# One order for every half-step of the first attention, with weighing a step behind, on eight cores

## The chip, the cores and the metric

One Trainium2 chip, all eight cores. The batch has eight items of 512 tokens by 256 channels, and each core works one item through the whole program; no core waits for another. The metric is the device time of the slowest core, in microseconds (us).

## What is computed

`x + attention part` and then `+ routed part`. Only the first piece is touched by the change: the attention inside `_L0_cond_ref`, 16 heads of 16 channels over 512 tokens, with a softmax over all tokens.

```python
def _attention(x, Wq, Wk, Wv, Wo):
    q = (x @ Wq.T).reshape(B, L, H, dh)
    k = (x @ Wk.T).reshape(B, L, H, dh)
    v = (x @ Wv.T).reshape(B, L, H, dh)
    attn = jnp.einsum('blhd,bmhd->bhlm', q, k) / scale
    p = jax.nn.softmax(attn, axis=-1)
    o = jnp.einsum('bhlm,bmhd->blhd', p, v).reshape(B, L, D)
    return o @ Wo.T
```

After it come a gated feed-forward layer, a second attention of local and linear heads, a rotation, and a routed layer with gathered tokens. They follow one another on each core.

## The kernel before

The program is written by hand for each engine: PE (TensorE), DVE (VectorE), ACT (ScalarE), POOL (GpSimd) and SP (SyncE) each run their list in the written order, and semaphores join the lists. An instruction that waits holds up all that stands behind it on its engine.

The first attention is computed twice over, in two forms that run side by side.

- **Maxima.** `scores(u)` (line 652) is one matmul of 64 rows by 512 columns: 128 query tokens of one head against all 512 keys. There are 64 units u, four tiles of queries for each of 16 heads. DVE takes the maximum of each unit (line 1102, a TENSOR_REDUCE of 128x512) into `mtok`. Three PSUM banks go round among the units, so `scores(u)` waits for the reduce of three units before. When a group of four heads has its 16 columns, `maxima(g)` on PE (line 663) turns them into rows, `maxima_row(g)` on ACT (line 434; for the last group DVE, line 1107) copies the rows to `mrow`, and SP sends them by two DMAs (line 304) into a spare row of `stack_q`. `maxima(g)` takes a place in the ring of banks: the unit three behind it (units 37 and 53 for groups 1 and 2) waits until the row is copied.
- **Weights.** `scores_less_max(h)` (line 678) gives, keys on rows, the scores with the maximum already subtracted by that spare row: a pair of matmuls per half-step h, 32 half-steps in all. Two half-steps make a step: one tile of 128 keys and one group of four heads; four steps make a group. `exps(h)` on ACT (line 441, 128x1024) makes the exponentials into one of two buffers `p_t`. `weigh(step, half)` on PE (line 691) multiplies a step's exponentials with the values, four matmuls of 32 columns for each half of the queries. `exps(2k)` writes the buffer of step k-2 and so waits for `weigh(k-2, 1)`. `scores_less_max(h)` waits for `exps(h-2)`, whose banks it takes.

A finished group leaves PSUM bank 6 by `heads_out` (ACT line 446 for groups 0 and 1, DVE line 1112 for group 2), which must be done before the next group's first weighing. PE then turns the heads over (`turned_heads`, line 707), DVE divides, PE turns them back (`shares_back`, line 717) and multiplies by the output weights (`output_a`, line 725). The last group goes through these one after the other; then `residual` (line 802) and the feed-forward layer follow.

`keep_warm(n, b)` (line 603) issues n matmuls whose result nobody reads. Units up to 23 (`LEAD` = 24) are computed ahead, between the projections; the list below begins where units 24 and 25 follow, with `FIRST` = 26.

In the loop over half-steps, even and odd ones have different orders. An even one weighs the second half of the step before, then issues `scores_less_max(h + 2)`, then two units. An odd one issues `scores_less_max(h + 2)`, a unit, the first half of its own step's weighing, and another unit. Units run out after half-step 16.

Of the kernel before, what the change touches and what calls it, by code (L numbers as in the profile page):

```python
# [16 lines left out]
NT, ND = L // P, D // P  # L17
# [54 lines left out]
def phase_dense(nc, t, dr):  # L72


    with ExitStack() as ctx:
# [3 lines left out]
        NG = H // 4  # L79
        NPAIR = H // 2  # L80
# [4 lines left out]
        def bank(k, n=1):  # L85
            return ps[:, k * BANK:(k + n) * BANK]
# [152 lines left out]
        STEPS = NT * NG  # L239
# [158 lines left out]
        def _(act):  # L398
# [37 lines left out]
            def exps(h):  # L436
                step, b = h // 2, h % 2
                act.wait_ge(s["st_ps"], 2 * h + 2)
                if step >= 2 and b == 0:
                    act.wait_ge(s["pv_done"], step - 1)  # L440
                act.activation(p_t[:, step % 2, 2 * b:2 * b + 2, :], halves(bank(exp_banks(h), 2)), ACT.Exp, scale=0.25)\  # L441
                    .then_inc(s["exp_done"], 1)
# [65 lines left out]
                stacked(pair)  # L508
            for h in range(2 * STEPS):
                exps(h)  # L510
                if h in (3, 11):
                    maxima_row(h // 8 + 1)
                if h in (9, 17):
                    heads_out(h // 8 - 1)
# [71 lines left out]
        def _(pe):  # L586
# [13 lines left out]
            def keep_warm(n, b, idle=stack_k[:, 0, :]):  # L600

                for _ in range(n):
                    pe.matmul(bank(b), idle[:, 0:P], idle, start=True, stop=True)
# [37 lines left out]
            def scores(u):  # L641

                pair, c, e = unit(u)
                rows = slice(64 * e, 64 * e + 64)
                pe.wait_ge(s["stack_ready"], 2 * (pair + 1))
                if u == LEAD + 2:
                    pe.wait_ge(s["mrow_ready"], 1)
                elif u - 3 in M_AFTER:
                    pe.wait_ge(s["mrow_ready"], M_AFTER.index(u - 3) + 2)
                else:  # L650
                    need(pe, "smax", u - 1 if u - 1 in M_AFTER or u - 2 in M_AFTER else u - 2)
                pe.matmul(bank(score_bank(u)), stack_q[rows, pair, c * P:(c + 1) * P], stack_k[rows, pair, :],  # L652
                          start=True, stop=True).then_inc(s["s_ps"], 1)

            def maxima(g):

                if g == 0:
                    pe.wait_ge(s["smax"], 4 * NT)
                    pe.wait_ge(s["va_ready"], 4)
                else:  # L660
                    pe.wait_ge(s["smax"], max(4 * NT * (g + 1), M_AFTER[g - 1] - 1))
                for k in range(NT):
                    last = pe.transpose(bank(maxima_bank(g))[0:4, k * P:(k + 1) * P], mtok[:, k, 4 * g:4 * g + 4], ident)
                last.then_inc(s["m_ps"], 1)

            def scores_less_max(h):

                step, b = h // 2, h % 2
                g, kt = step // NT, step % NT
                if kt == 0 and b == 0:  # L670
                    pe.wait_ge(s["mrow_back"], 32 * (g + 1))
                need(pe, "exp_done", h - 1)
                if h == 1:
                    pe.wait_ge(s["smax"], LEAD)
                pair = 2 * g + b
                for e in range(2):
                    rows = slice(64 * e, 64 * e + 64)
                    pe.matmul(bank(exp_banks(h) + e), stack_k[rows, pair, kt * P:(kt + 1) * P],  # L678
                              stack_q[rows, pair, :], start=True, stop=True).then_inc(s["st_ps"], 1)

            def weigh(step, half):

                g, kt = step // NT, step % NT
                pe.wait_ge(s["exp_done"], 2 * step + 2)
                if kt == 0 and g and half == 0:
                    pe.wait_ge(s["osb_ready"], g)
                if step == STEPS - NT and half:
                    pe.wait_ge(s["smax"], UNITS)
                cols = half_cols(half)
                for j in range(4):  # L690
                    last = pe.matmul(bank(weigh_bank(g, half))[STRIP * j:STRIP * (j + 1), cols],  # L691
                                     va[:, kt, 4 * g + j, :], p_t[:, step % 2, j, cols],
                                     start=(kt == 0 and (half == 0 or g == NG - 1)), stop=(kt == NT - 1),
                                     skip_group_check=True)
                if half or step == STEPS - 1:
                    last.then_inc(s["pv_done"], 1)

            def turned_heads(g, tiles=range(NT)):

                half = tiles[0] // 2  # L700
                if half:
                    pe.wait_ge(s["last_osb"], 1)
                else:
                    pe.wait_ge(s["osb_ready"], g + 1)
                    need(pe, "shares_done", g)
                for k in tiles:
                    last = pe.transpose(bank(den_bank(g, half))[:, k * P:(k + 1) * P], osb[:, g % 2, k * P:(k + 1) * P], ident)
                last.then_inc(s["den_ps"], 1)

            def shares_back(pair, tiles=range(NT)):  # L710

                half = tiles[0] // 2
                if pair == 0:
                    pe.wait_ge(s["mrow_ready"], NG)
                pe.wait_ge(s["shares_done"], 2 + 2 * pair + half)
                for k in tiles:
                    last = pe.transpose(bank(BACK_BANKS[pair][half])[:, k * P:(k + 1) * P], shares_tok[:, pair, k, :], ident)
                last.then_inc(s["turned_back"], 1)

            def output_a(pair, tiles):  # L720
                pe.wait_ge(s["oT_ready"], 1 + pair * (1 + tiles[0] // 2))
                if pair == 0:
                    pe.wait_ge(s["w_rest"], 48)
                for k in tiles:
                    last = pe.matmul(bank(SUM_BANKS[k // 2])[:, (k % 2) * D:(k % 2 + 1) * D],
                                     heads_t[:, pair, k * P:(k + 1) * P], wo[:, pair, :],
                                     start=(pair == 0 and k % 2 == 0), stop=(pair == 1 and k % 2 == 1),
                                     skip_group_check=True)
                    if pair and k % 2:
                        last.then_inc(s["ao_ps"], 1)  # L730
# [204 lines left out]
            for n, stages in enumerate(work):  # L935
                for u in range(2 * n, 2 * n + 2):
                    scores(u)
                for stage, which in stages:
                    stage(which)
            pe.wait_ge(s["stack_ready"], 2 * NPAIR)  # L940
            pe.wait_ge(s["va_ready"], 4)
            keep_warm(3, 4)
            for u in range(LEAD, FIRST):
                scores(u)
                keep_warm(1, 4)
            keep_warm(3, 4)
            for h in range(2):
                scores_less_max(h)
                scores(FIRST + 2 * h)
                scores(FIRST + 2 * h + 1)  # L950

            def score_and_maxima(u):
                if u < UNITS:
                    scores(u)
                    if u in M_AFTER[:2]:
                        maxima(M_AFTER.index(u) + 1)

            for h in range(2 * STEPS):
                u = FIRST + 4 + 2 * h
                if h % 2 == 0:  # L960
                    if h:
                        weigh(h // 2 - 1, 1)
                    if h + 2 < 2 * STEPS:
                        scores_less_max(h + 2)
                    score_and_maxima(u)
                    score_and_maxima(u + 1)
                    if h in (20, 22, 26):
                        turned_heads(h // 3 - 6)
                    if h == 24:
                        shares_back(0)  # L970
                    if h in (28, 30):
                        output_a(0, [h // 2 - 14])
                else:
                    if h + 2 < 2 * STEPS:
                        scores_less_max(h + 2)
                    else:
                        pe.wait_ge(s["exp_done"], h)
                        output_a(0, range(2, NT))
                    score_and_maxima(u)
                    weigh(h // 2, 0)  # L980
                    score_and_maxima(u + 1)
                    if h == 17:
                        maxima(NG - 1)
            weigh(STEPS - 1, 1)
            turned_heads(NG - 1, range(0, 2))
            turned_heads(NG - 1, range(2, NT))
            shares_back(1, range(0, 2))
# [1350 lines left out]
```

## Time and profile before

| | us |
|---|---|
| median of 3 runs (lowest, highest) | 299.58 (299.32, 300.49) |
| the profiled execution's own time | 298.37 |
| its span on the slowest core (core 2; all cores 293.3 to 296.6) | 296.6 |
| busy in that span: PE, weight load, DVE, ACT, POOL | 277.6, 208.9, 185.5, 160.1, 128.1 |
| from 40.12 us, the first `scores_less_max`, to 85.85 us, the turning of the last heads | 45.73 |

The span runs from the first to the last instruction of a core; the 1.8 us around it belong to the run's time. Times below count from the span's start. Busy time of PE counts every matmul from its start to its modelled end, so that 94% does not mean that it works at its peak. A matmul of 64 rows uses half of the array, and two that use different halves run at once.

### The profile page before, as it was taken

The numbers are of one execution on the slowest core, as the hardware profiler recorded it, in microseconds if no ns is written. First come the engines' busy times: TensorE is split into PE (matmuls) and PEld (weight loads), VectorE is DVE, ScalarE is ACT, GpSimd is POOL, SyncE is SP. The second block draws the span as 40 slices with busy tenths as digits, with TensorE's granted clock in tenths as the row PEclk, the third lists the DMA queues.
The fourth block names the chain that finished last, engine by engine and source line by source line (L and its number), as shares of the span: only waits on it lengthen the run. The fifth ranks groups of instructions, "written<-read, shape, count | busy, mean of one in ns | idle before, by whom it ended". The sixth has DMA issues, their size and how long they took to land. (4 is left out here: it accounts for less than half of the span.)

```text
span 296.6 us, 5251 instructions; the slowest of 8 cores (293.3 to 296.6 us)
## 1 busy us (share of the span) xinstructions
PE 277.6 (94%) x1966; PEld 208.9 (70%) x1966; DVE 185.5 (63%) x435; ACT 160.1 (54%) x384; POOL 128.1 (43%) x96
## 2 busy tenths in 40 slices
PE   8999899999997999999988997997999999999993
PEld 6645544444455788869866875897979998998872
DVE  2248978884416598534794157666788366758662
ACT  3453846777834312344756152547863795683820
POOL 4126448700001007700558265362679389764300
PEclk9999999999999999999979979999999999999998
DMA  6991230000007900000000049042000000000002
GB/s 187 260 291 43 104 123 22 1 3 1 2 0 205 297 33 2 0 0 2 0 1 2 0 141 257 33 141 71 2 0 2 3 1 0 2 0 2 1 0 73
DMA packets 5577, 17.12 MB, mean 58 GB/s; under 512 B 544, under 2 KB 2336, under 8 KB 5168
## 3 DMA queue, kind: packets, MB, share of 16 engines
q1 hardware_dynamic: 5120, 13.64, 15.6%
q0 software_dynamic: 432, 3.15, 2.9%
q8 instruction: 16, 0.26, 0.4%
q14 instruction: 9, 0.07, 0.1%
HBM read 16.23 MB, written 0.52 MB: 56 GB/s over the span
## 5 line engine op out<-in xcount | busy, mean ns | idle before, releaser
L1102 DVE TENSOR_REDUCE mtok<-ps 128x1 f32<-128x512 f32 x64 | 40.1, 683 | 8.4 <-PE ps L652 8.2
L441 ACT ACTIVATE p_t<-ps 128x1024 f32<-128x1024 f32 x32 | 31.2, 1021 | 9.3 <-PE ps L678 9.1
L1633 ACT ACTIVATE p<-ps,fneg 128x129 f32<-128x129 f32 x64 | 22.6, 375 | 7.5 <-DVE fneg L2070 7.5
L652 PE MATMUL ps<-stack_k,stack_q 64*128 64x512 f32 x64 | 23.0, 441 | 1.3 <-DVE mtok L1102 1.0
L1554 POOL TENSOR_TENSOR p<-p,frec 128x1032 f32<-128x1032 f32 x7 | 13.4, 1912 | 24.6 <-DVE frec L2078 24.6
L691 PE MATMUL ps<-p_t,va 128*32 128x256 f32 x256 | 19.0, 388 | 0.0
L1543 POOL TENSOR_TENSOR w_lo<-raw_second,w_hi 128x1024 fp32r<-128x1024 f32 x6 | 14.3, 2406 | 10.7 <-ACT w_hi L1581 10.7
L652 PEld LDWEIGHTS ps<-stack_k,stack_q 64*128 64x128 f32 x64 | 9.7, 184 | 12.4 <-issue 9.2
L2020 DVE SCALAR_TENSOR_TENSOR not_after<-ps,logits,mask_b 128x512 bf16<-128x512 f32 (+3 forms) x32 | 15.5, 541 | 4.7 <-PE ps L1728 4.7
L1751 PE MATMUL ps<-xg_hi,w_hi 128*128 128x256 f32 (+1 forms) x64 | 18.3, 286 | 0.1
L329 POOL TENSOR_TENSOR small<-small 128x4 f32<-128x4 f32 x2 | 2.1, 1040 | 36.7 <-DVE small L1272 36.7
L1751 PE MATMUL ps<-xg_lo,w_hi 128*128 128x256 f32 (+1 forms) x64 | 17.7, 277 | 0.0
L1751 PE MATMUL ps<-xg_hi,w_lo 128*128 128x256 f32 (+1 forms) x64 | 17.7, 277 | 0.0
L678 PE MATMUL ps<-stack_q,stack_k 64*128 64x512 f32 x64 | 15.8, 463 | 0.0
L2070 DVE TENSOR_REDUCE fneg<-ps 128x4 f32<-128x516 f32 x16 | 10.7, 688 | 7.6 <-PE ps L1751 7.4
L462 ACT ACTIVATE tg<-ps 128x512 f32<-128x512 f32 x8 | 4.8, 598 | 17.7 <-PE ps L751 17.7
L1543 POOL TENSOR_TENSOR w_lo<-raw_first,w_hi 128x1024 fp32r<-128x1024 f32 x6 | 14.1, 2373 | 0.0
L1633 ACT ACTIVATION_READ_ACCUMULATOR p<-ps,fneg 128x1 f32 x64 | 13.7, 213 | 0.0
L1751 PEld LDWEIGHTS ps<-xg_hi,w_hi 128*128 128x128 f32 x64 | 12.1, 190 | 0.4 <-ACT xg_lo L1604 0.2
L1751 PEld LDWEIGHTS ps<-xg_hi,w_lo 128*128 128x128 f32 x64 | 12.2, 190 | 0.0
L1751 PEld LDWEIGHTS ps<-xg_lo,w_hi 128*128 128x128 f32 x64 | 12.1, 190 | 0.0
L678 PEld LDWEIGHTS ps<-stack_q,stack_k 64*128 64x128 f32 x64 | 6.2, 183 | 7.4 <-issue 5.3
(323 smaller groups left out, 820.0 us busy)
## 6 DMA issues: line engine op xcount, KB each, us to landing
mlp_raw<-in_wm POOLq DMA_DIRECT2D x3, 1024.0 KB, 6.4
raw_first<-in_ws SPq DMA_DIRECT2D x6, 512.0 KB, 5.7
raw_second<-in_ws SPq DMA_DIRECT2D x6, 512.0 KB, 4.2
wall<-in_wc SPq DMA_DIRECT2D x1, 2312.0 KB, 14.6
wa<-in_wa SPq DMA_DIRECT2D x2, 512.0 KB, 7.4
wb_raw<-in_wb SPq DMA_DIRECT2D x1, 896.0 KB, 12.5
x<-in_x SPq DMA_DIRECT2D x1, 512.0 KB, 3.8
out<-x SPq DMA_DIRECT2D x4, 128.0 KB, 2.8
```

The lines of the kernel that those rows point to most:

```text
L441: act.activation(p_t[:, step % 2, 2 * b:2 * b + 2, :], halves(bank(exp_banks(h), 2)), ACT.Exp, scale=0.25)\
L462: act.activation(tg[:, m % 2, :], bank(2 + m % 2), ACT.Tanh, scale=0.5).then_inc(s["tg_ready"], 1)
L652: pe.matmul(bank(score_bank(u)), stack_q[rows, pair, c * P:(c + 1) * P], stack_k[rows, pair, :], start=True, stop=True).then_inc(s["s_ps"], 1)
L678: pe.matmul(bank(exp_banks(h) + e), stack_k[rows, pair, kt * P:(kt + 1) * P], stack_q[rows, pair, :], start=True, stop=True).then_inc(s["s ...
L691: last = pe.matmul(bank(weigh_bank(g, half))[STRIP * j:STRIP * (j + 1), cols], va[:, kt, 4 * g + j, :], p_t[:, step % 2, j, cols], start=( ...
L1102: dve.tensor_reduce(mtok[:, c, column:column + 1], bank(score_bank(u)), AX, ALU.max).then_inc(s["smax"], 1)
L1543: pool.tensor_tensor(w_lo[:, g % 2, piece(c)], w_raw[g % 2][:, piece(c)], w_hi[:, g % 2, piece(c)].bitcast(F32), ALU.subtract).then_inc(s[ ...
L1554: pool.tensor_tensor(p[:, c, :, :], p[:, c, :, :], frec[:, FH * c:FH * c + FH, None].to_broadcast([P, FH, S1]), ALU.mult).then_inc(s["p_re ...
L1633: act.activation(p[:, u // 2, h, :], bank(2 * (u % 2) + a // 2)[:, (a % 2) * S1:(a % 2 + 1) * S1], ACT.Exp, bias=fneg[:, c:c + 1], accum_o ...
L1751: last = pe.matmul(out, a, b, start=(k == 0), stop=(k == len(pairs) - 1))
L2020: dve.scalar_tensor_tensor(not_after[:, m % AHEAD, j, j * P:], bank(ROW_BANKS[m])[:, j * P:], logits[:, j, r:r + 1], mask_b[:, 0:L - j * P ...
L2070: dve.tensor_reduce(fneg[:, 4 * u:4 * u + 4].rearrange("p (a c) -> p a c", a=2), bank(2 * (u % 2), 2).rearrange("p (a n) -> p a n", a=2)[: ...
```

## The change

It rewrites PE's order in the first attention, and the place of two copies on ACT.

- **Start.** PE no longer waits for ACT's last copy of `stack_k` ahead of units 24 and 25, but for the one before. Three, one, one and three fillers there become two; two follow each of the first two `scores_less_max`, and two more stand in half-steps 0 and 1.
- **Half-steps.** All have one order: four weighing matmuls, two units, `scores_less_max(h + 2)`. Half-step h weighs half `h % 2` of step `h // 2 - 1`: weighing lags by a step. In half-steps 10, 18 and 26, which open a group, the weighing comes after the units.
- **Rows of maxima.** ACT copies the rows of groups 1 and 2 after `exps(4)` and `exps(12)` instead of `exps(3)` and `exps(11)`.
- **Tail.** `turned_heads` stands in half-steps 19, 21 and 27 instead of 20, 22 and 26, `shares_back(0)` in 23 instead of 24. Both halves of the last step are weighed after the loop, and one tile of `output_a(0, ...)` comes ahead of them, one behind them.

Two fillers more than before (10 instead of 8) are all that is added; nothing else is computed or left out.

```diff
@@ ACT
-                if h in (3, 11):
+                if h in (4, 12):
                     maxima_row(h // 8 + 1)
@@ PE
-            pe.wait_ge(s["stack_ready"], 2 * NPAIR)
+            pe.wait_ge(s["stack_ready"], 2 * NPAIR - 2)
             pe.wait_ge(s["va_ready"], 4)
-            keep_warm(3, 4)
+            keep_warm(2, 4)
             for u in range(LEAD, FIRST):
                 scores(u)
-                keep_warm(1, 4)
-            keep_warm(3, 4)
             for h in range(2):
                 scores_less_max(h)
                 scores(FIRST + 2 * h)
                 scores(FIRST + 2 * h + 1)
+                pe.wait_ge(s["stack_ready"], 2 * NPAIR)
+                keep_warm(2, 6)
...
             for h in range(2 * STEPS):
                 u = FIRST + 4 + 2 * h
-                if h % 2 == 0:
-                    if h:
-                        weigh(h // 2 - 1, 1)
-                    if h + 2 < 2 * STEPS:
-                        scores_less_max(h + 2)
-                    score_and_maxima(u)
-                    score_and_maxima(u + 1)
-                    if h in (20, 22, 26):
-                        turned_heads(h // 3 - 6)
...
-                else:
-                    if h + 2 < 2 * STEPS:
-                        scores_less_max(h + 2)
-                    else:
-                        pe.wait_ge(s["exp_done"], h)
-                        output_a(0, range(2, NT))
-                    score_and_maxima(u)
-                    weigh(h // 2, 0)
-                    score_and_maxima(u + 1)
-                    if h == 17:
-                        maxima(NG - 1)
+                opens_group = h in (10, 18, 26)
+                if h < 2:
+                    keep_warm(2, 6)
+                elif not opens_group:
+                    weigh(h // 2 - 1, h % 2)
+                score_and_maxima(u)
+                score_and_maxima(u + 1)
+                if opens_group:
+                    weigh(h // 2 - 1, 0)
+                if h + 2 < 2 * STEPS:
+                    scores_less_max(h + 2)
+                if h == 17:
+                    maxima(NG - 1)
+                if h in (19, 21, 27):
+                    turned_heads(h // 3 - 6 if h < 27 else 2)
+                if h == 23:
+                    shares_back(0)
+                if h in (28, 30):
+                    output_a(0, [h // 2 - 14])
+            pe.wait_ge(s["exp_done"], 2 * STEPS - 1)
+            output_a(0, [2])
+            weigh(STEPS - 1, 0)
             weigh(STEPS - 1, 1)
+            output_a(0, [3])
```

Three places show what moves. In the rows, the line tells the operation: 652 a unit of scores, 678 `scores_less_max`, 691 weighing, 663 `maxima`, 603 a filler, 707 `turned_heads`; in brackets stand the semaphores waited for.

PE around the first row of maxima, before (from half-step 2's unit 34 to half-step 4):

```order
L652 MATMUL ps<-stack_k,stack_q 128x512 [waits smax,stack_ready]
L663 MATMUL ps<-co,mtok 4x128 [waits smax]
L663 MATMUL ps<-co,mtok 4x128 x3
L652 MATMUL ps<-stack_k,stack_q 128x512 [waits smax,stack_ready]
L678 MATMUL ps<-stack_q,stack_k 128x512 [waits exp_done]
L678 MATMUL ps<-stack_q,stack_k 128x512
L652 MATMUL ps<-stack_k,stack_q 128x512 [waits smax,stack_ready]
L691 MATMUL ps<-p_t,va 32x256 [waits exp_done]
L691 MATMUL ps<-p_t,va 32x256 x3
L652 MATMUL ps<-stack_k,stack_q 128x512 [waits mrow_ready,stack_ready]
```

and with the change:

```order
L652 MATMUL ps<-stack_k,stack_q 128x512 [waits smax,stack_ready]
L663 MATMUL ps<-co,mtok 4x128 [waits smax]
L663 MATMUL ps<-co,mtok 4x128 x3
L652 MATMUL ps<-stack_k,stack_q 128x512 [waits smax,stack_ready]
L678 MATMUL ps<-stack_q,stack_k 128x512 [waits exp_done]
L678 MATMUL ps<-stack_q,stack_k 128x512
L691 MATMUL ps<-p_t,va 32x256 [waits exp_done]
L691 MATMUL ps<-p_t,va 32x256 x3
L652 MATMUL ps<-stack_k,stack_q 128x512 [waits smax,stack_ready]
L652 MATMUL ps<-stack_k,stack_q 128x512 [waits mrow_ready,stack_ready]
L678 MATMUL ps<-stack_q,stack_k 128x512 [waits exp_done]
L678 MATMUL ps<-stack_q,stack_k 128x512
```

Unit 37, the one that waits for `mrow_ready`, now stands ahead of half-step 3's `scores_less_max(5)`, and right after `weigh(0, 1)`. Units 50 to 53 and group 2 repeat this in half-steps 10 and 11.

ACT at the same place, the difference:

```order
 L441 ACTIVATE p_t<-ps 128x1024 [waits st_ps] x4
+L441 ACTIVATE p_t<-ps 128x1024 [waits pv_done,st_ps]
 L434 ACTIVATE mrow<-ps 4x512 [waits mrow_back,m_ps]
-L441 ACTIVATE p_t<-ps 128x1024 [waits pv_done,st_ps]
 L441 ACTIVATE p_t<-ps 128x1024 [waits st_ps]
```

The exponential that now stands ahead of the row is `exps(4)`, the first that waits for a weighing (`pv_done`).

PE in the tail, one step with a turning, before:

```order
L691 MATMUL ps<-p_t,va 32x256 [waits exp_done]
L691 MATMUL ps<-p_t,va 32x256 x3
L691 MATMUL ps<-p_t,va 32x256 [waits exp_done]
L691 MATMUL ps<-p_t,va 32x256 x3
L678 MATMUL ps<-stack_q,stack_k 128x512 [waits exp_done]
L678 MATMUL ps<-stack_q,stack_k 128x512
L707 MATMUL ps<-co,osb 128x128 [waits osb_ready]
L707 MATMUL ps<-co,osb 128x128 x3
L678 MATMUL ps<-stack_q,stack_k 128x512 [waits exp_done]
L678 MATMUL ps<-stack_q,stack_k 128x512
```

and with the change:

```order
L691 MATMUL ps<-p_t,va 32x256 [waits exp_done]
L691 MATMUL ps<-p_t,va 32x256 x3
L678 MATMUL ps<-stack_q,stack_k 128x512 [waits exp_done]
L678 MATMUL ps<-stack_q,stack_k 128x512
L691 MATMUL ps<-p_t,va 32x256 [waits exp_done]
L691 MATMUL ps<-p_t,va 32x256 x3
L678 MATMUL ps<-stack_q,stack_k 128x512 [waits exp_done]
L678 MATMUL ps<-stack_q,stack_k 128x512
L707 MATMUL ps<-co,osb 128x128 [waits shares_done,osb_ready]
L707 MATMUL ps<-co,osb 128x128 x3
```

The two weighings of a step, which stood together where no units are left, are now parted by a pair of `scores_less_max`.

## Rows read from the trace of the kernel before

**Rows 1.** Windows of core 2: length, busy us and count by engine, granted clock, DMA.

```profile
40.12:48.47 8.35, 7.81 (x53) 3.49 (x52) 6.83 (x11) 5.58 (x7) 3.47 (x3) 1.00 0.36 126
48.47:56.54 8.07, 8.07 (x73) 3.50 (x72) 7.03 (x13) 6.55 (x8) 7.92 (x3) 1.00 0.02 4
56.54:60.10 3.56, 3.56 (x29) 1.53 (x28) 3.08 (x5) 2.14 (x4) 1.34 (x1) 1.00 0.00 0
60.10:68.70 8.60, 8.01 (x76) 3.39 (x75) 6.97 (x12) 7.01 (x8) 0.00 (x0) 1.00 0.01 3
68.70:85.85 17.15, 17.08 (x169) 8.26 (x168) 5.54 (x17) 12.33 (x13) 0.00 (x0) 1.00 0.01 1
```

**Rows 2.** Timeline, a step of PE: start, length, engine, operation, count.

```profile
49.04 0.51 PE L678 MATMUL ps<-stack_q,stack_k 64*128 64x512 f32 x2
49.38 0.39 PE L652 MATMUL ps<-stack_k,stack_q 64*128 64x512 f32 x2
...
49.85 0.39 PE L652 MATMUL ps<-stack_k,stack_q 64*128 64x512 f32 x1
50.17 0.64 PE L691 MATMUL ps<-p_t,va 128*32 128x256 f32 x8
50.74 0.49 PE L652 MATMUL ps<-stack_k,stack_q 64*128 64x512 f32 x1
```

**Rows 3.** Timeline of DVE: the reduces of units 18 to 23 and 26 to 33.

```profile
33.76 3.68 DVE L1102 TENSOR_REDUCE mtok<-ps 128x1 f32<-128x512 f32 x6
...
40.89 4.87 DVE L1102 TENSOR_REDUCE mtok<-ps 128x1 f32<-128x512 f32 x8 [1.10 <-PE ps L652]
```

**Rows 4.** Timeline of PE and ACT ahead of the loop.

```profile
34.85 0.68 ACT L418 ACTIVATE stack_k<-ps,co 128x512 fp32r<-128x512 f32 x1
...
35.30 0.97 PE L652 MATMUL ps<-stack_k,stack_q 64*128 64x512 f32 x2
...
36.81 0.96 PE L603 MATMUL ps<-stack_k 128*128 128x512 f32 x3 [0.54 <-ACT stack_k L418]
```

**Rows 5.** DMA view of 34 to 38 us in slices of 0.1 us.

```profile
GB/s 0 0 0 0 0 0 0 0 0 0 0 0 41 0 0 0 0 0 0 41 0 0 0 82 0 0 0 0 0 0 0 0 0 0 0 0 0 0 0 0
```

**Rows 6.** Timeline: `exps(0)` to `exps(3)`, `maxima(1)` and its row.

```profile
40.69 4.03 ACT L441 ACTIVATE p_t<-ps 128x1024 f32<-128x1024 f32 x4 [3.93 <-PE ps L678]
...
46.14 0.60 PE L663 MATMUL ps<-co,mtok 128*4 128x128 f32 x4
...
46.77 0.59 ACT L434 ACTIVATE mrow<-ps 4x512 fp32r<-4x512 f32 x1 [2.06 <-PE ps L663]
```

**Rows 7.** Timeline of a step of the tail, and group 2's heads leaving.

```profile
72.38 1.07 PE L691 MATMUL ps<-p_t,va 128*32 128x256 f32 x16
73.38 0.50 PE L678 MATMUL ps<-stack_q,stack_k 64*128 64x512 f32 x2
73.81 0.66 PE L707 MATMUL ps<-co,osb 128*128 128x128 f32 x4
74.40 0.49 PE L678 MATMUL ps<-stack_q,stack_k 64*128 64x512 f32 x2
...
75.96 0.69 DVE L1112 COPY osb<-ps 128x512 f32<-128x512 f32 x1 [0.67 <-PE ps L691]
```

**Rows 8.** Timeline of PE at the attention's end.

```profile
83.22 1.56 PE L725 MATMUL ps<-wa,heads_t 128*128 128x256 f32 x6
84.71 1.07 PE L691 MATMUL ps<-p_t,va 128*32 128x256 f32 x16
```

**Rows 9.** Cores: span and mean granted clock; then two windows of core 3.

```profile
core 2: 296.6 us, clock 0.984
core 4: 293.5 us, clock 0.994
92.00:95.10 3.10, 1.39 (x10) 1.04 (x10) 1.53 (x4) 1.69 (x4) 0.49 (x1) 1.00 0.95 260
95.20:98.50 3.30, 3.30 (x10) 2.51 (x9) 1.94 (x4) 0.67 (x1) 0.00 (x0) 0.53 0.98 282
```

More of the change, by code:

```diff
@@ L959, in _ @@
                 u = FIRST + 4 + 2 * h
-                if h % 2 == 0:
-                    if h:
-                        weigh(h // 2 - 1, 1)
-                    if h + 2 < 2 * STEPS:
-                        scores_less_max(h + 2)
-                    score_and_maxima(u)
-                    score_and_maxima(u + 1)
-                    if h in (20, 22, 26):
-                        turned_heads(h // 3 - 6)
[L969 to L972, printed above, removed]
-                else:
-                    if h + 2 < 2 * STEPS:
-                        scores_less_max(h + 2)
-                    else:
-                        pe.wait_ge(s["exp_done"], h)
-                        output_a(0, range(2, NT))
-                    score_and_maxima(u)
-                    weigh(h // 2, 0)
-                    score_and_maxima(u + 1)
-                    if h == 17:
-                        maxima(NG - 1)
+                opens_group = h in (10, 18, 26)
[20 more added lines that the diff above has]
+            weigh(STEPS - 1, 0)
             weigh(STEPS - 1, 1)
+            output_a(0, [3])
             turned_heads(NG - 1, range(0, 2))
```

## The prediction

> **What bounds the kernel now.** I read the windows first, cut at half-steps 0, 4, 10, 12 and 18 and at the turning of the last heads [rows 1]. PE is busy in 44.5 of the 45.7 us, DVE in 29.5, ACT in 33.6, and PE's clock is granted in full in all five. So the attention lasts as long as PE's list, and the change acts through two things: what a half-step costs on PE, and where PE has to wait. What comes after the attention starts from PE's last product there, so I carry a gain or loss to the end one to one.
>
> Next, one step of PE [rows 2]. After a weighing starts, the next operation starts 0.57 later. The first pair of 64-row matmuls then takes 0.34 until the next, pairs in a run 0.235 (two from 49.38 to 49.85), and the last one 0.32 until the weighing. Six half-steps take 8.07 us, a step 2.69, a half-step 1.345 [rows 1]. Of the step, 1.70 lie between 49.04 and 50.74, the second weighing is 0.57, and the lone unit between the two weighings therefore costs 0.42.
>
> DVE is close behind [rows 3]: eight reduces in 4.87 and six in 3.68 give 0.60 a unit, 2.4 a step. ACT takes 1.0 an exponential (four in 4.03) and starts one 0.07 after PE's pair ends (40.12 + 0.50 to 40.69) [rows 6].
>
> **The change part by part.** Times below are on the clock of this execution.
>
> *Start: 2.9 gained.* PE sits idle 0.54 for ACT's last copy and then runs eight fillers and two units until 40.12 [rows 4]. The copy now waited for is done at 34.85 + 0.68 = 35.53. PE leaves unit 23 at 36.27; two fillers of 0.23 and a switch bring units 24 and 25 to 36.9. The rows of group 0, which the first `scores_less_max` waits for, have landed by 36.4: nothing of theirs moves after that [rows 5]. So it starts at 37.2 instead of 40.12. Bounds: 2.5 if the filler and the units come apart, 3.2 without fillers. The eight other fillers stand where PE waits for DVE anyhow: the reduce of unit 23 ends at 33.76 + 3.68 = 37.44, each further unit takes 0.60, so a half-step takes 1.2 there, and PE's own 0.57 + 0.34 + 0.32 = 1.23 no more than that. I cost them at nothing; without that cover they would be 0.5 a pair, 2.0 in all.
>
> *First row of maxima: 1.75 lost.* With reduces end to end from 37.44, unit 33's ends at 43.4, and `maxima(1)` (0.6, [rows 6]) stands between units 34 and 35, which puts unit 35 at 43.8 and `weigh(0, 1)` at 44.3. It ends 0.64 later, at 44.95. Only now may `exps(4)` start: it writes the buffer just weighed. It takes until 46.0, the row 0.59 more, and unit 37, which waits for the row, runs at 46.7 instead of beside unit 36 at 44.95. PE stands still for 1.75, and behind the waiting unit are queued `scores_less_max(5)`, hence `exps(5)`, and the next weighing. Before, it was the other way about: ACT waited 2.06 for `maxima(1)` and then copied at once [rows 6]. Half-step 4 starts at 47.3: 10.1 after the first `scores_less_max`, where it was 8.35 [rows 1]. Bounds: 1.2 (row on ACT as soon as the exponential's 0.9) to 2.1.
>
> *Half-steps 4 to 9: 0.55 gained.* 0.57 + 0.34 + 0.32 = 1.23 against 1.345; a lone unit has become half of a pair. DVE's 1.2 is now as long as PE's, and a unit must find its bank free, so I take 1.25: six take 7.5 instead of 8.07. Bounds: nothing (DVE holds it at 1.345) to 0.85 (DVE's 1.2).
>
> *Second row: 1.95 lost.* Half-step 10 opens a group. `maxima(2)` comes after one unit and waits some 0.5 for DVE; unit 51 follows at 1.2, the weighing at 1.6, `scores_less_max(12)` at 2.2, half-step 11's weighing from 2.6 to 3.25. Then `exps(12)`, the row, and unit 53 at 4.9, half-step 12 at 5.5, where it was 3.56 [rows 1]. Bounds 1.4 to 2.3.
>
> *Half-steps 12 to 17: 0.6 gained.* Four at 1.25 are 5.0. In 16 the last two units go out after 0.57; 0.5 and two reduces later `maxima(3)` runs, 0.5 until the next: together 8.0 instead of 8.60 [rows 1]. Bounds 0 to 0.9.
>
> *Tail: 1.75 lost.* Without units, PE's step was 1.00 for two weighings together, 0.43, 0.59 for a turning and 0.42, 2.44 [rows 7]. Now the weighings stand apart: 2 x 0.57 + 2 x 0.42 + 0.59 = 2.57. Six steps lose 0.85 with rounding. The copy of group 2's heads, 0.69 on DVE [rows 7], had two pairs and a turning in front of the next group's weighing; now one pair of 0.42 is left, and PE waits 0.45. At the end `output_a`'s tile (0.5, three in 1.5 [rows 8]) stands between the last weighing and the turning, which waits for ACT's copy anyhow for a part of it, and one more weighing falls behind half-step 30: 0.45. Bounds 1.0 to 2.5. The row of two weighings at 1.00 against twice 0.57 prices a switch from one size of tile to another and back at 0.14. The Trainium skill, "TensorEngine Tiling", section "Key Properties", says the same in kind: a change of tiling mode drains TensorE. By that rule the steps with a turning have five changes instead of four, and at the 0.09 by which rows 2 part a switch from a pair in a run the six steps lose about 0.6, and the sum would be 1.15 instead of 1.4.
>
> Sum: -2.9 + 1.75 - 0.55 + 1.95 - 0.6 + 1.75 = **+1.4 us**. The profiled execution took 298.37 and would take 299.8; the median of the runs is 1.2 above it, so the forecast is 299.58 + 1.4 = 301.0, 0.47% more. About 0.5%, 1.5 us, is what a measurement of this kernel can tell from no change, so this sits at the upper edge of no difference.
>
> **Rivals.**
>
> *The clock falls in a row wait (slower).* Core 3 shows the price: after PE ran 1.39 of 3.10 us, the next 3.30 were granted 0.53 [rows 9], so about 1.6 us of PE's work were lost; whole spans with one such stretch more differ by 3.1 (cores 2 and 4). In the two new waits PE stands still 1.75 and 1.7 us, longer than anywhere in the present loop. Against it: all of rows 1 is at 1.00, and the PE of core 3 had less to do than it will have around a wait. It decides if the granted clock at 45 to 50 or 58 to 63 us is under 1.00 on the slowest core: 302.6, twice 304.2. The Trainium skill, "TensorE: Matmul & The Clock Gate", section "A second HAM failure mode: psum-queue depth-cycling", says that pauses between groups of matmuls, coming often enough, make the clock swing between its two levels; no row of this loop shows it yet.
>
> *DVE takes over (slower).* If the ring of three banks holds a half-step at 1.345, the gains of 0.55 and 0.6 are gone: 302.1. For it: two units arrive at once and DVE has 0.03 to spare.
>
> *Switches cost less (no change).* Should a pair go into a weighing at 0.235 instead of 0.32, twelve half-steps of the tail save 1.1 and the others 0.5, held by DVE's 1.2: 299.4. Nothing in the rows shows it, but a run of two pairs with a weighing on both sides is not in them either.
>
> *A stretch at the low clock is spared (faster).* The slowest cores have two, the quick ones one. Moving the attention's end against them could spare one, 3.1: 297.9. Every slow core would have to lose it.
>
> **How the numbers follow.** The forecast's schedule 0.55, of which 0.31 within 0.5% and 0.24 above it; the clock 0.13 and DVE 0.12, both slower; cheaper switches 0.12, of which 0.02 faster; a spared stretch 0.08, of which 0.06 faster. So faster 0.08, within 0.5% 0.43, slower 0.49. The range takes in the terms' bounds as far as they come together, about 1.2 to either side, DVE and one fall of the clock above, cheaper switches below: 299.3 to 303.2. The forecast's schedule alone has 300.1 to 301.9. The range leaves out two falls and the spared stretch.
>
> **What would show it.** In the changed kernel's trace: the first L678 near 37.2; PE idle before a lone L652, with ACT's L434 right ahead of it, near 45 to 46.7 and again some 13 us later, for 1.6 to 1.9 each; half-steps of 1.23 to 1.26 between; single L691 groups of 0.57 in the tail, six steps of 2.0 and 2.6; PE waiting for DVE's L1112 ahead of the last group; the last heads turned near 87.2. The prediction is wrong if the row waits are under 1 us, if the first L678 starts after 38.5, or if the tail takes no longer than 17.2.

## The result, and the profile after

The changed kernel takes **303.85 us** (five runs, 303.56 to 304.61), the one before 299.58 beside it: a ratio of 1.0147, interval 1.0124 to 1.0171. That is 4.3 us slower, and above the range of the prediction. The ratios leave out executions in which the cores of one die ran slower as a whole, and each is taken against the kernel before as it ran beside it (medians of 298.74 to 299.58), so they differ a little from quotients of the medians printed here. The profiled execution took 303.81. Its page, with the busy time of each engine and then the granted clock of PE in 40 slices:

```profile
span 302.0 us, 5255 instructions; the slowest of 8 cores (297.0 to 302.0 us)
...
PE 281.2 (93%) x1967; PEld 207.7 (69%) x1968; DVE 185.5 (61%) x435; ACT 160.1 (53%) x384; POOL 128.2 (42%) x96
...
PEclk9999999959999799999999988999999999999999
```

DVE, ACT and POOL are busy as long as before, so nothing has become costlier in itself. The slice with the 5 starts at 60.4 us, in the attention; before, the windows there were granted in full [rows 1]. The view of the cores shows that the cores differ:

```profile
core 0: 302.0 us, clock 0.977
...
core 7: 297.0 us, clock 0.994
```

So there are two losses to tell apart: one in the schedule, which core 7 shows by itself (its clock stays up through the attention), and one in the clock. First core 7, in windows cut at the same half-steps as rows 1 (length, busy us and count of PE, weight load, DVE, ACT, POOL, granted clock, DMA):

```profile
36.08:47.15 11.07, 9.33 (x54) 4.06 (x51) 8.68 (x15) 5.59 (x6) 5.39 (x3) 1.00 0.27 95
47.15:54.81 7.66, 7.66 (x73) 3.12 (x73) 7.05 (x12) 5.49 (x7) 7.48 (x3) 1.00 0.01 3
54.81:60.78 5.97, 4.16 (x31) 1.58 (x29) 3.22 (x6) 3.33 (x5) 4.65 (x2) 1.00 0.00 1
60.78:68.89 8.11, 7.96 (x75) 3.13 (x74) 6.89 (x11) 5.94 (x7) 0.00 (x0) 1.00 0.01 3
68.89:88.28 19.39, 18.91 (x177) 7.88 (x177) 5.84 (x17) 13.42 (x15) 0.00 (x0) 1.00 0.00 1
```

PE idles 1.74 us in the first window: 1.33 for the first row of maxima, and 0.41, as in the kernel before, for a reduce of DVE ahead of it. In the third it idles 1.81, of which 1.63 are the second row. The two stretches of plain half-steps, the second and the fourth, are shorter than before. The tail is longer with 0.48 of idle time, so it is mostly PE's own list that grew there. Now PE's timeline of core 7 (start, length, operation, count, idle time before and its releaser):

```profile
34.19 0.96 PE L652 MATMUL ps<-stack_k,stack_q 64*128 64x512 f32 x2
...
36.08 0.51 PE L678 MATMUL ps<-stack_q,stack_k 64*128 64x512 f32 x2
...
37.50 0.73 PE L603 MATMUL ps<-stack_k 128*128 128x512 f32 x2
38.16 0.50 PE L678 MATMUL ps<-stack_q,stack_k 64*128 64x512 f32 x2
...
44.12 0.64 PE L691 MATMUL ps<-p_t,va 128*32 128x256 f32 x8
44.69 0.50 PE L652 MATMUL ps<-stack_k,stack_q 64*128 64x512 f32 x1
46.52 0.47 PE L652 MATMUL ps<-stack_k,stack_q 64*128 64x512 f32 x1 [1.33 <-ACT mrow L434]
...
57.45 0.64 PE L691 MATMUL ps<-p_t,va 128*32 128x256 f32 x8
58.02 0.49 PE L652 MATMUL ps<-stack_k,stack_q 64*128 64x512 f32 x1
60.15 0.46 PE L652 MATMUL ps<-stack_k,stack_q 64*128 64x512 f32 x1 [1.63 <-ACT mrow L434]
...
71.47 0.64 PE L691 MATMUL ps<-p_t,va 128*32 128x256 f32 x8
72.04 0.49 PE L678 MATMUL ps<-stack_q,stack_k 64*128 64x512 f32 x2
72.46 0.64 PE L691 MATMUL ps<-p_t,va 128*32 128x256 f32 x8
...
74.04 0.64 PE L691 MATMUL ps<-p_t,va 128*32 128x256 f32 x8
...
79.15 0.64 PE L691 MATMUL ps<-p_t,va 128*32 128x256 f32 x8 [0.48 <-DVE osb L1111]
...
87.75 0.70 PE L725 MATMUL ps<-wa,heads_t 128*128 128x256 f32 x2
88.28 0.60 PE L707 MATMUL ps<-co,osb 128*128 128x128 f32 x4
```

Unit 37 starts 1.83 after unit 36 (46.52 - 44.69), unit 53 2.13 after unit 52, each right behind the weighing of the buffer that the exponential ahead of the copy needs. ACT at the same places, `exps(4)` and `exps(12)` and the copies behind them:

```profile
44.89 1.02 ACT L441 ACTIVATE p_t<-ps 128x1024 f32<-128x1024 f32 x1 [1.78 <-PE ps L691]
45.81 0.57 ACT L434 ACTIVATE mrow<-ps 4x512 fp32r<-4x512 f32 x1
...
58.51 1.02 ACT L441 ACTIVATE p_t<-ps 128x1024 f32<-128x1024 f32 x1 [1.86 <-PE ps L691]
59.43 0.57 ACT L434 ACTIVATE mrow<-ps 4x512 fp32r<-4x512 f32 x1
```

Before, ACT waited for PE's `maxima` and copied at once [rows 6]. Now it waits for a weighing, then runs an exponential, and PE waits for both.

Last, what happened on the cores that end late: windows of core 0 from the second wait on.

```profile
56.80:60.20 3.40, 2.16 (x20) 0.69 (x19) 1.53 (x3) 1.54 (x3) 0.91 (x1) 1.00 0.01 2
60.20:63.60 3.40, 3.02 (x15) 1.20 (x15) 0.75 (x2) 1.26 (x2) 0.00 (x0) 0.50 0.01 2
63.60:67.00 3.40, 3.40 (x22) 0.90 (x20) 2.52 (x4) 1.86 (x2) 0.00 (x0) 0.50 0.03 5
```

Behind the stretch with the wait, in which PE was busy 2.16 of 3.40 us, the clock is granted at half (1.2 GHz) for 6.8 us. Cores 1 and 5 show the same, core 4 two stretches of 3.4 us, one behind each wait, core 6 one behind the first wait; cores 2, 3 and 7 none in the attention. It is no property of the cores: in another run core 7 took 300.7 us at a mean clock of 0.975 and core 1 297.1 at 0.994.

### The profile page after: what moved, and what is told of

Its sections match the earlier page's. It is cut to its first block and busy times, and to the rows that moved or that the text cites. A ratio compares the mean times of both kernels' runs of the same rounds, so it can differ in the third digit from the quotient of the medians.

```text
span 302.0 us, 5255 instructions; the slowest of 8 cores (297.0 to 302.0 us)
## 1 busy us (share of the span) xinstructions
PE 281.2 (93%) x1967; PEld 207.7 (69%) x1968; DVE 185.5 (61%) x435; ACT 160.1 (53%) x384; POOL 128.2 (42%) x96
## 5 line engine op out<-in xcount | busy, mean ns | idle before, releaser
L652 PE MATMUL ps<-stack_k,stack_q 64*128 64x512 f32 x64 | 21.9, 490 | 4.2 <-ACT mrow L434 3.0
L691 PE MATMUL ps<-p_t,va 128*32 128x256 f32 x256 | 21.6, 413 | 0.5 <-DVE osb L1111 0.5
L678 PE MATMUL ps<-stack_q,stack_k 64*128 64x512 f32 x64 | 16.6, 466 | 0.0
L691 PEld LDWEIGHTS ps<-p_t,va 128*32 128x32 f32 x256 | 5.3, 111 | 10.6 <-issue 9.7
```

## The experiments

In all kernels the full result is computed. Beside the ratio to the kernel before I read one distance in each trace, on cores whose clock stays at 1.00 through the attention: from unit 22 (35.30 in [rows 4]) to the turning of the last heads (85.85 in [rows 1]). It is 50.56 us before and 54.09 after (34.19 to 88.28 above). On the cores of the changed kernel whose clock fell it is longer: 55.58 on core 6, with one stretch of 3.4 us, and 56.82 to 57.05 on the four with 6.8 in all. Behind the attention the program takes 208.7 to 212.3 us in these traces, depending on where the clock falls there (before, 210.69 on core 3, with the fall of [rows 9], and 208.77 on core 4). So the distance shows the schedule, and the time of the slowest core follows it only to a microsecond or two.

**1. rows_back: the two copies back where they were.** Edit of the changed kernel:

```diff
-                if h in (4, 12):
+                if h in (3, 11):
                     maxima_row(h // 8 + 1)
```

> The changed kernel with the rows of groups 1 and 2 copied after exps(3) and exps(11) again. Theory (PE's order): the two waits of PE for the row (1.83 and 2.13 us on core 7) go, and the falls of the clock that follow them with them; about 0.8 us of the slowest core. 303.85 - 1.8 - 2.1 - 0.8 = 299.1, between 298.6 and 299.9; no pause of PE over 1 us between half-steps 2 and 12, granted clock 1.00 in the attention on every core. Rival (the rest of the new order costs most of it): the time stays over 301.

298.66 us, ratio 0.9990 (0.9973 to 1.0006). The distance is 50.40, the clock 1.00 from 36 to 90 us on all eight cores. Core 2, from unit 22 to the last turning, with units 36 and 37 as a pair without a wait:

```profile
34.12 0.97 PE L652 MATMUL ps<-stack_k,stack_q 64*128 64x512 f32 x2
...
44.64 0.50 PE L652 MATMUL ps<-stack_k,stack_q 64*128 64x512 f32 x2
...
84.51 0.60 PE L707 MATMUL ps<-co,osb 128*128 128x128 f32 x4
```

So the place of the two copies makes up the whole loss: 3.69 of schedule (54.09 - 50.40), and the falls of the clock with it.

**2. rows_late_only: the same move in the kernel before.**

```diff
-                if h in (3, 11):
+                if h in (4, 12):
                     maxima_row(h // 8 + 1)
```

> The kernel before, with nothing but the rows copied after exps(4) and exps(12). Theory (the copy is late only because exps(4) and exps(12) wait for a weighing that the new order issues right ahead): in the old order those weighings are done a half-step earlier, the copy is ready before unit 37, no wait: 299.6, between 299.1 and 300.1. Rival (copying an exponential later costs a wait in any order): 302 to 303.5 with pauses of PE of over 1 us ahead of units 37 and 53.

298.86 us, ratio 1.0002 (0.9985 to 1.0018), distance 50.54. By itself the move costs nothing. It is the late copy together with the new order that costs. That the lag of the weighing is the part of the order that matters is read from the timelines above; no run changes the lag alone.

**3. waits_filled: the changed kernel with PE kept busy in the two row waits.** Six fillers between the two units. The semaphore in the edit asks for `exps(3)` and `exps(11)`, which are done by then, so the fillers start right behind units 36 and 52:

```diff
                 score_and_maxima(u)
+                if h in (3, 11):
+                    pe.wait_ge(s["exp_done"], h + 1)
+                    keep_warm(6, 2)
                 score_and_maxima(u + 1)
```

> The changed kernel with six fillers (1.4 us of PE) ahead of unit 37 and of unit 53, into a bank that is free there: the waits stay as long, but PE is not still in them. Theory (the schedule alone loses some 3.4, the clock's falls after the waits 0.8 of the slowest core): 303.0, between 302.5 and 303.5, clock 1.00 in the attention on every core, quick cores still near 297 to 298. Rival (the falls of the clock are most of the loss, the schedule loses the 1.4 that was forecast): 300.5 to 301.3.

302.47 us, ratio 1.0120 (1.0094 to 1.0145). Core 0 of this kernel from 44 to 68 us:

```profile
44.00:68.00 24.00, 23.77 (x195) 10.13 (x192) 18.03 (x29) 15.22 (x17) 12.13 (x4) 1.00 0.05 19
```

and cores 0 and 7 of the changed kernel up to the moment at which core 0 falls:

```profile
44.00:60.20 16.20, 13.43 (x112) 5.23 (x112) 11.83 (x19) 10.08 (x12) 12.13 (x4) 1.00 0.05 21
...
44.00:60.20 16.20, 13.06 (x112) 5.12 (x111) 11.64 (x18) 10.32 (x12) 12.13 (x4) 1.00 0.14 58
```

With the pauses filled the clock is 1.00 in the attention on all eight cores: the pauses bring the falls. The distance is 54.35, so the schedule's loss stays, 3.6 us by the ratio. The falls were worth the rest, some 0.8 (0.0027 of 300); the two intervals overlap, so the size is uncertain. It is less than the 2.7 that a fallen core loses in the attention, since now another core is the slowest: core 1, whose clock falls behind the attention and which takes 210.95 there. Of cores 0 and 7 the one that was busier up to 60.20 fell, so the busy time does not tell which will.

**4. start_only: the new start alone, in the kernel before.** The copy waited for, the fillers ahead of half-step 0 and those behind the first two `scores_less_max`, as in the change:

```diff
-            pe.wait_ge(s["stack_ready"], 2 * NPAIR)
+            pe.wait_ge(s["stack_ready"], 2 * NPAIR - 2)
...
-            keep_warm(3, 4)
+            keep_warm(2, 4)
             for u in range(LEAD, FIRST):
                 scores(u)
-                keep_warm(1, 4)
-            keep_warm(3, 4)
...
                 scores(FIRST + 2 * h + 1)
+                pe.wait_ge(s["stack_ready"], 2 * NPAIR)
+                keep_warm(2, 6)
```

> The kernel before, with nothing but the new start: the earlier copy waited for, two fillers ahead of units 24 and 25, none between them, two after each of the first two pairs of scores_less_max. Theory (PE's list sets the attention's end): weigh(0, 1) moves from 9.6 us after unit 22 to 7.4, and all that follows with it: 299.58 - 2.2 = 297.4, between 296.9 and 298.2. Rival (DVE, whose reduces are end to end there, takes the gain back within the next steps): 299 or more.

296.80 us, ratio 0.9925 (0.9897 to 0.9952). The first `scores_less_max` comes 1.90 after unit 22 instead of 4.82, 2.92 earlier, but the distance is only 2.02 shorter, 48.54. The missing 0.9 is lost right behind it, in half-steps 0 to 3; run 5 takes a part of it out.

**5. start_bare: the same without its four fillers in the loop over the first two `scores_less_max`.**

```diff
                 pe.wait_ge(s["stack_ready"], 2 * NPAIR)
-                keep_warm(2, 6)
```

> The kernel before with the new start alone, without its four fillers after the first two pairs of scores_less_max. Theory (these fillers are on PE's path): another 0.5 us over the new start alone, up to DVE's bound: ratio 0.9925 - 0.0017 = 0.991, between 0.989 and 0.9925. Rival (hidden behind DVE): 0.9925. Second rival (the clock falls without them): over 0.994 with a granted clock under 1.00 at 36 to 46 us.

301.97 us, ratio 1.0086 (1.0053 to 1.0119). Cores 0 and 1, windows of 36 to 40 us, ahead of the fall on core 0, and of 46 to 58:

```profile
36.00:40.00 4.00, 3.36 (x15) 1.58 (x13) 4.00 (x8) 2.61 (x4) 3.42 (x2) 1.00 0.00 0
46.00:58.00 12.00, 12.00 (x67) 4.64 (x69) 6.47 (x11) 6.27 (x7) 10.21 (x4) 0.54 0.01 2
...
36.00:40.00 4.00, 3.33 (x16) 1.80 (x16) 4.00 (x8) 2.67 (x3) 3.92 (x2) 1.00 0.00 0
46.00:58.00 12.00, 12.00 (x104) 5.35 (x106) 10.28 (x17) 8.75 (x11) 11.04 (x4) 1.00 0.01 4
```

On core 1 the distance is 48.25, 0.3 shorter than with the fillers: they do lie on PE's path. On three cores (0, 4, 7) the clock falls at about 40 us and stays down for some 17 us, which costs 7 (55.2 to 55.4 instead of 48.25). So the fillers cost 0.3 and save far more. What does sort the cores is when, in the clock records of the trace, the full clock is first noted: 28.54 to 28.81 us ahead of unit 22 on the three that fell, 28.97 to 29.48 on the five that did not. In run 8 it is 28.46 to 29.32 against 29.55 to 29.74. No run moved that moment, so it is a sign and not a shown cause.

**6. no_loop_fillers: the changed kernel without its eight fillers in half-steps.**

```diff
                 pe.wait_ge(s["stack_ready"], 2 * NPAIR)
-                keep_warm(2, 6)
...
-                if h < 2:
-                    keep_warm(2, 6)
-                elif not opens_group:
+                if h >= 2 and not opens_group:
                     weigh(h // 2 - 1, h % 2)
```

> The changed kernel without the eight fillers of the first half-steps (the two ahead of unit 24 stay). Theory (a pair of fillers costs PE 0.66 in front of each pair of units, over DVE's 1.2 a half-step): 0.9 gained, weigh(0, 1) at 9.0 us after unit 22 instead of 9.9, ratio 1.0147 - 0.0030 = 1.0117, if the clock stays up there. Rival (they are hidden behind DVE, as forecast): no gain, 1.0147. Second rival (without them the clock falls at 36 to 46 us): a granted clock under 1.00 there and a ratio of 1.017 or more.

308.44 us, ratio 1.0281 (1.0229 to 1.0334). The clock falls at 39.0 to 41.5 us on all eight cores. Core 0, 36 to 46 us:

```profile
36.00:46.00 10.00, 9.32 (x38) 4.06 (x41) 7.71 (x13) 4.10 (x4) 4.79 (x2) 0.65 0.32 105
```

No core stayed up, so the fillers' own cost can't be read from this run; runs 5, 8 and 9 give it.

**7. tail_grouped: the changed kernel with both weighings of a step together from half-step 18 on.**

```diff
+                elif h >= 18:
+                    if h % 2 == 0:
+                        weigh(h // 2 - 1, 0)
+                        weigh(h // 2 - 1, 1)
                 elif not opens_group:
...
-                if opens_group:
+                if opens_group and h < 18:
                     weigh(h // 2 - 1, 0)
```

> The changed kernel with the tail's weighings side by side again: from half-step 18 on an even half-step weighs both halves of the step before, an odd one none. Theory (twelve weighings standing alone cost 0.07 each more than in pairs, and the copy of group 2's heads is no longer covered): 0.85 + 0.45 gained, 1.3 against the changed kernel, so a ratio to the kernel before of 1.0147 - 0.0043 = 1.010, between 1.008 and 1.012; the tail's 12 half-steps 1.3 shorter. Rival (ACT's exponentials set the tail, since exps(2k) waits for a weighing): no change, 1.0147.

303.25 us, ratio 1.0116 (1.0076 to 1.0156): three cores still fell, so the ratio tells little. The distance tells more: 52.44, so 1.65 shorter. A step of its tail on core 1:

```profile
71.52 1.07 PE L691 MATMUL ps<-p_t,va 128*32 128x256 f32 x16
72.52 0.74 PE L678 MATMUL ps<-stack_q,stack_k 64*128 64x512 f32 x4
73.19 0.66 PE L707 MATMUL ps<-co,osb 128*128 128x128 f32 x4
73.77 1.07 PE L691 MATMUL ps<-p_t,va 128*32 128x256 f32 x16
```

The step takes 2.25, where the parted one above took 2.57 (71.47 to 74.04): 1.00 for two weighings against 2 x 0.57, and 0.67 for two pairs against 2 x 0.42.

**8. all_mended: copies back, tail grouped, both output tiles ahead of the last weighings, and no fillers in half-steps**, all in the changed kernel (the edits of runs 1, 6 and 7), and

```diff
-            output_a(0, [2])
+            output_a(0, range(2, NT))
             weigh(STEPS - 1, 0)
             weigh(STEPS - 1, 1)
-            output_a(0, [3])
```

> The changed kernel with rows copied after exps(3) and exps(11), without the eight fillers, with the tail's weighings side by side, and with both last tiles of output_a ahead of the last weighings. Theory (the terms add): 0.999 as with the rows back, less 0.9 + 1.3 + 0.35 = 2.55 us or 0.0085: ratio 0.990, between 0.987 and 0.993, 1 us or less from the new start alone (0.9925). Rival (the gains are not of one path and don't add): 0.995 or more.

300.09 us, ratio 1.0021 (0.9998 to 1.0044). On cores 1, 4 and 7 the distance is 48.16, the shortest so far; on the other five the clock falls between 39 and 50 us, and the time shows nothing of the gain.

**9. mended_with_fillers: run 8 with the eight fillers kept.**

> The changed kernel with rows after exps(3) and exps(11), the tail's weighings side by side, both last tiles of output_a ahead of the last weighings, and all its fillers. Theory (the eight fillers cost 0.63 of PE and keep its clock up): 48.16 + 0.63 = 48.8 us from unit 22 to the last turning on every core, granted clock 1.00 in the attention everywhere, ratio 0.999 - 0.0053 = 0.994, between 0.991 and 0.996. Rival (the clock falls at 39 to 50 us with the fillers too, the pairs being what PE does less in): over 1.0.

296.55 us, ratio 0.9903 (0.9884 to 0.9923); clock 1.00 through the attention on all cores, distance 48.8. The fillers cost 0.6 of distance against run 8 (48.8 - 48.16) and are worth 3.5 us of time. Of the 2.9 us gained on the kernel before the distance shows 1.8; the other 1.1 lie outside the attention, and I did not trace them. Core 1, from the first `scores_less_max` to half-step 4's weighing:

```profile
36.16 0.50 PE L678 MATMUL ps<-stack_q,stack_k 64*128 64x512 f32 x2
...
45.47 0.64 PE L691 MATMUL ps<-p_t,va 128*32 128x256 f32 x8
```

and the same two places in run 8, without fillers:

```profile
35.94 0.49 PE L678 MATMUL ps<-stack_q,stack_k 64*128 64x512 f32 x2
...
44.59 0.64 PE L691 MATMUL ps<-p_t,va 128*32 128x256 f32 x8
```

Half-step 4 is reached 9.31 after the first `scores_less_max` with fillers and 8.65 without; it was 8.35 before and 11.07 with the change. So of the change's 2.7 there, 1.76 are the row wait, 0.66 the fillers, and 0.3 the longer way of the new order.

**10. half_step_lag: the new start, and one order with a lag of half a step less.** In the kernel before, with run 4's start; the copies and the tail stay as they were:

```diff
+                if h < 17:
+                    opens_group = h == 9
+                    if h and not opens_group:
+                        weigh((h - 1) // 2, (h - 1) % 2)
+                    score_and_maxima(u)
+                    score_and_maxima(u + 1)
+                    if opens_group:
+                        weigh((h - 1) // 2, 0)
+                    scores_less_max(h + 2)
-                if h % 2 == 0:
+                elif h % 2 == 0:
```

> The kernel before with the new start and, up to half-step 16, one order for all half-steps (weighing, two units, scores_less_max), but weighing lagging by half a step only, rows after exps(3) and exps(11), and the tail of before. Theory (pairing the lone unit is worth 0.1 a half-step, and the lag by a whole step buys nothing but fillers): from unit 22 to the turning of the last heads 47.4 us on a core whose clock stays up, where the new start alone has 48.54; ratio 0.9925 - 0.0037 = 0.989, between 0.987 and 0.992. Rival (pairs gain only with the whole lag, since scores_less_max stands behind its exponentials): 48.5 or more, 0.9925.

**295.04 us, ratio 0.9869** (0.9827 to 0.9911): faster than both kernels. The clock is 1.00 through the attention on all cores, and the distance is 48.04: half a microsecond less than the start alone gives, on every core. The time of run 4 cannot be told from this one (the intervals overlap), and of the 3.9 us gained on the kernel before the distance shows 2.5. Core 1 at the place of the first row wait:

```profile
44.55 0.64 PE L691 MATMUL ps<-p_t,va 128*32 128x256 f32 x8
45.11 0.50 PE L652 MATMUL ps<-stack_k,stack_q 64*128 64x512 f32 x2
45.45 0.40 PE L678 MATMUL ps<-stack_q,stack_k 64*128 64x512 f32 x2
45.78 0.64 PE L691 MATMUL ps<-p_t,va 128*32 128x256 f32 x8
```

Units 36 and 37 follow the weighing as a pair, without a wait. A distance of 47.4 had been expected: the half-steps alternate at 1.23 and 1.33 here too (44.55 to 45.78), and half-step 9, which opens a group, gives some back. What the longer one of each two waits for I did not settle.

## Why the prediction was wrong

The terms of the sum, on a core whose clock stayed up (core 7 above against core 2 of before; the numbers of before are those of [rows 1], and 4.82 from unit 22 to the first `scores_less_max`):

| term | before | forecast | measured |
|---|---|---|---|
| start | 4.82 | -2.9 | 1.89: -2.93 |
| to half-step 4, first row | 8.35 | +1.75 | 11.07: +2.72 |
| half-steps 4 to 9 | 8.07 | -0.55 | 7.66: -0.41 |
| half-steps 10 and 11, second row | 3.56 | +1.95 | 5.97: +2.41 |
| half-steps 12 to 17 | 8.60 | -0.6 | 8.11: -0.49 |
| tail | 17.15 | +1.75 | 19.39: +2.24 |
| sum | 50.55 | +1.4 | 54.09: +3.54 |

The sum was 2.1 short: 1.0 in the first half-steps, 0.5 each at the second row and in the tail, the rest in the plain half-steps.

**Right** were the mechanisms and most prices. The start came to a hundredth. The first row wait was put at 1.75 and lasts 1.83, with `exps(4)` and the copy in the order described; run 1 shows that the two waits cost 3.69 together, run 2 that the late copy alone does not bring them. The plain half-steps are shorter, by a little less than said (1.28 on average against 1.25). A step of the tail with a turning was put at 2.57 and takes 2.57, one without at 2.0 and takes 2.0; the wait for group 2's copy was put at 0.45 and is 0.48.

**Wrong step: fillers costed at nothing.** The eight fillers of the first half-steps were said to "stand where PE waits for DVE anyhow", because a half-step there would take 1.2 on DVE and 1.23 on PE. But 1.23 holds a weighing of 0.57; a pair of fillers takes its place at 0.66 (37.50 to 38.16), which makes 1.33 of the half-step, and DVE's cover is gone by then. Runs 8 and 9 measure it: 0.66 by half-step 4, 0.6 of the whole distance. The eight take 2.64 of PE's list (4 x 0.66), so DVE covered three quarters of it: the fallback in the text, 2.0 in all, was too dear, and nothing was too cheap. Another 0.3 lies in the first half-steps even with neither fillers nor row wait (8.65 against 8.35). I put this down to DVE, and to the same cause the 0.6 that run 5 still lacks. Its timelines in runs 5 and 8, both core 1, speak for it:

```profile
29.35 13.29 DVE L1101 TENSOR_REDUCE mtok<-ps 128x1 f32<-128x512 f32 x22 [0.66 <-PE ps L652]
...
29.50 13.47 DVE L1101 TENSOR_REDUCE mtok<-ps 128x1 f32<-128x512 f32 x22
```

Without the fillers, 22 reduces come without a pause, up to units 33 and 34; before, DVE had 1.10 of idle time there at once [rows 3]. PE begins earlier, but finds DVE still at the units ahead. That DVE sets the pace there is shown by these rows; no run changed DVE's part, so that the whole 0.3 and 0.6 are its doing is argued.

**Mis-sized: the second row.** 2.4 instead of 1.95. Unit 53 waits 2.13, not 1.7. The copy and the exponential last as long as at the first row (0.92 to the copy, both times), but `exps(12)` starts 0.42 after its weighing's modelled end (57.45 + 0.64 to 58.51), `exps(4)` only 0.13. In run 1 `exps(12)` too starts after 0.13, so the delay goes with the late copy; what holds it I have not found. The order costs 0.4 there even without the wait (in run 1 the two half-steps take 3.95, before 3.56).

**Mis-sized: the tail.** 2.24 instead of 1.75. The steps and the wait are as forecast, so the rest, some 0.96 (2.24 - 0.8 - 0.48) instead of 0.45, lies at the end. One weighing more, 0.57, follows half-step 30. The tiles of `output_a` now stand one by one and take 2.42 (three at 0.63, the last at 0.53) instead of 2.12, where three in a run took 1.5 ahead of the last weighings [rows 8]. The last tile was to be covered in part by ACT's copy, but the turning follows it at once (87.75 + 0.53 = 88.28). Run 7 gets 1.65 back by grouping alone. As for the rule of the Trainium skill that I weighed ("TensorEngine Tiling (Array Packing)", section "Key Properties", a change of tiling mode drains TensorE), the trace agrees in kind: the step in run 7, with three changes instead of five, is 0.32 shorter, 0.16 a change.

**The rival that came true beside it: the clock.** "The clock falls in a row wait" had a chance of 0.13, because the nearest fall in the trace of before followed a stretch with less for PE to do (1.39 of 3.10 us [rows 9]). Here it fell behind a stretch of 2.16 in 3.40 (core 0), and on five cores of eight. Any one of them can decide a time that is the slowest core's, and I should have asked for the chance over eight cores. The price of one fall, 1.6, was right on the core (55.58 - 54.09 = 1.5 on core 6), and 6.8 us at half the clock cost 2.7 to 3.0 on the four others. In the time, run 3 puts it at some 0.8 us of the 4.3; the rest is schedule. The section of the Trainium skill named with that rival ("TensorE: Matmul & The Clock Gate", "A second HAM failure mode: psum-queue depth-cycling") has frequent short pauses between groups of matmuls make the clock swing. Here a single pause was enough: core 6 fell behind the first alone, cores 0, 1 and 5 behind the second, and filling both stopped it.

The other rivals: DVE didn't take over (7.66, not 8.07, for six half-steps), switches weren't cheaper in the tail, and no stretch at the low clock was spared. Its price of 3.1 was a misreading: of the 3.1 between cores 2 and 4 of before, 1.17 lie ahead of unit 22 (35.30 against 34.13), and the stretch makes up the 1.95 behind the attention (210.72 against 208.77).

What would have led to a better number: but for the start, every term was too low, by 0.1 to 1.0. The fillers and the tail's tiles at least were priced in their new place by what stood around them in the old one.

## What to carry to other kernels

A copy that others wait for must not stand behind an instruction that a new order makes late: before work is made to lag, list on every engine what waits for the lagging piece, and what is queued behind it. Fillers have a price, that of what they displace, and a use, which shows only when they are gone: price them by the row in the place where they stand, and take them out only with a look at the granted clock of every core. Where the time is that of the slowest of eight cores, a fall of the clock that is possible on each is likely on one.

## What the runs showed of the hardware

- A wait in which PE stood idle for 1.3 or 1.6 us in a busy loop was followed by half the clock for 3.4 or 6.8 us, on some cores and not on others with the same list, and on other cores in another run. With the waits filled no core fell (run 3).
- Without fillers in the first half-steps, where PE waits for DVE's reduces, the clock fell and stayed down for 10 to 17 us (runs 5, 6, 8). The busy time ahead of the fall does not tell it: in run 5 PE was busy 3.36 of 4.00 us on a core that then fell, and 3.33 on one that did not.
- Matmuls of one tile size in longer runs are cheaper: two pairs of 64-row matmuls between weighings take 0.67, twice one pair 0.84.
